# A macaron block on one core: first activations transposed by TensorE, weight groups in alternating PSUM banks

## What was changed

- The first group's fp16 parts are transposed on PE by products with an fp16 identity into the gate and up banks, and ACT copies them to SBUF. DVE computes the first normalised rows; ACT did.
- Weight group 0 is scaled and transposed without its butterfly; DVE takes the sum and difference of the transposed halves. POOL's butterflies of groups 1 to 3 have three buffers and start once both fp16 parts of x are written.
- Groups use banks T and Dn in turn (transposes, then the products into the same pair). Group 1 is transposed after chunk 0; groups 1 and 3 are folded between gate and up of chunks 1 and 4, group 3 transposed between those of chunk 3.
- Group 2 is scaled ahead of chunk 0 and group 3 in it. On even chunks of the first job the gate's products with HI weights come first, and only the last two wait for the LO weights. The down weights are scaled ahead of the chunks, and feta_scales runs in chunk 4 ahead of the last butterfly of the down weights.
- PE multiplies the identity by itself 17 times around the transpose of the small vectors.

```diff
@@ -114,10 +114,12 @@
         warm = sb("warm", [P, 1])
         mone = sb("mone", [P, TT])
 
-        wb = sb("wb", [P, 2, 2, 2, D])
+        wb = sb("wb", [P, 3, 2, 2, D])
+        identh = sb("identh", [P, P], F16)
         wds = sb("wds", [P, 2, 2, NC, P])
         bfl = sb("bfl", [P, 2, 2, SLOT])
         wdT = sb("wdT", [P, 2, SLOT])
+        wT0 = wdT[:, 0]
         rowi = sb("rowi", [P, P], I32)
         coli = sb("coli", [P, P], I32)
         par = sb("par", [P, P], I32)
@@ -167,6 +169,8 @@
         GB = [G[0], G[1], T[0]]
         UB = [U[0], U[1], T[1]]
         LAST = [GB[0], UB[0], GB[1], UB[1]]
+        QB = [T, Dn]
+        XB = [[G[0], G[1]], [U[0], U[1]]]
         TWD = [T[1], T[0], T[1], T[0]]
         HWD = [Dn[0], Dn[1], Dn[0], Dn[1]]
 
@@ -180,7 +184,8 @@
         x_in = [sem(f"x_in{g}") for g in range(NGRP)]
         x0_in = [sem(f"x0_in{h}") for h in range(2)]
         x_out = sem("x_out")
-        xT0_in = sem("xT0_in")
+        x0_T = sem("x0_T")
+        xT0_ready = [sem(f"xT0_ready{h}") for h in range(2)]
         xT_in = sem("xT_in")
         iotas = sem("iotas")
         consts = sem("consts")
@@ -192,7 +197,8 @@
         rinv_ready = sem("rinv_ready")
         w_scaled = sem("w_scaled")
         w_T = sem("w_T")
-        wb_ready = [sem(f"wb_ready{q}") for q in range(NG)]
+        wT0_ready = sem("wT0_ready")
+        wb_ready = sem("wb_ready")
         bfl_ready = sem("bfl_ready")
         w_fold = sem("w_fold")
         whi_ready = sem("whi_ready")
@@ -213,7 +219,6 @@
         feta_ready = sem("feta_ready")
         wdhi_ready = sem("wdhi_ready")
         wdlo_ready = sem("wdlo_ready")
-        scales_ready = sem("scales_ready")
         clip_ready = sem("clip_ready")
         coef_ready = sem("coef_ready")
         w_mix_ready = sem("w_mix_ready")
@@ -252,9 +257,9 @@
 
             eng.wait_ge(wn_in[2 * q + kind], 16)
             src = wn[:, kind, 2 * q:2 * q + 2, :].rearrange("p m (a k) -> p m a k", a=2)
-            dst = wb[:, q % 2, kind].rearrange("p m (a k) -> p m a k", a=2)
+            dst = wb[:, q % 3, kind].rearrange("p m (a k) -> p m a k", a=2)
             for a, op in enumerate((ALU.add, ALU.subtract)):
-                eng.tensor_tensor(dst[:, :, a], src[:, :, 0], src[:, :, 1], op).then_inc(wb_ready[q], 1)
+                eng.tensor_tensor(dst[:, :, a], src[:, :, 0], src[:, :, 1], op).then_inc(wb_ready, 1)
 
         block = ctx.enter_context(nc.Block())
 
@@ -297,19 +302,10 @@
             def transpose_rows(X, slot):
 
                 for h in (HI, LO):
-                    sp.wait_ge(xhl_ready, X * 2 + 2 + h + 1)
+                    sp.wait_ge(xhl_ready, X * 2 + h + 1)
                     sp.dma_start_transpose(xT[:, slot, h].rearrange("p t k s -> p (t k) s"),
                                            xhl[:, h].rearrange("p t d -> p (t d)")).then_inc(xT_in, 16)
 
-            def transpose_first():
-                for h2 in range(2):
-                    for h in (HI, LO):
-                        sp.wait_ge(xhl_ready, 2 * h2 + h + 1)
-                        sp.dma_start_transpose(
-                            xT[:, 0, h, HT * h2:HT * h2 + HT].rearrange("p t k s -> p (t k) s"),
-                            xhl[:, h, HT * h2:HT * h2 + HT].rearrange("p t d -> p (t d)")).then_inc(xT0_in, 16)
-
-            transpose_first()
             for g in range(2, NGRP):
                 sp.dma_start(xs[:, g, :, :], x_d[g]).then_inc(x_in[g], 16)
             for j in range(1, NJ):
@@ -349,9 +345,8 @@
             pool.wait_ge(consts, 3)
             pool.wait_ge(ln_small[PREP], 1)
             pool.tensor_tensor(rstd[:, PREP], ve[:, PREP], mhalf[:, :], ALU.pow).then_inc(ln_small[PREP], 1)
+            pool.wait_ge(xhl_ready, 2)
             for q in range(1, NG):
-                if q >= 2:
-                    pool.wait_ge(w_T, q - 1)
                 for kind in (UP, GATE):
                     w_butterfly(pool, q, kind)
 
@@ -409,42 +404,53 @@
 
         @block.tensor
         def _(pe):
-
-            pe.wait_ge(rows_in, 4 * 16)
-            pe.wait_ge(ident_ready, 1)
-            pe.transpose(G[0][:, 0:NROWS], rows[:, :], ident[0:NROWS, 0:NROWS]).then_inc(rows_T, 1)
+            def rows_transpose():
+                pe.wait_ge(rows_in, 4 * 16)
+                pe.transpose(Dn[0][:, 0:NROWS], rows[:, :], ident[0:NROWS, 0:NROWS]).then_inc(rows_T, 1)
 
             def w_transposes(q):
-                if q >= 1:
-                    pe.wait_ge(bfl_ready, 2 * q)
+                src = wn[:, :, 0:2] if q == 0 else wb[:, q % 3]
+                if q >= 2:
+                    pe.wait_ge(wlo_ready, 2 * (q - 1))
                 for kind in (UP, GATE):
                     for i in range(2):
                         pe.wait_ge(w_scaled, 4 * q + 2 * kind + i + 1)
                         for kb in range(KB):
-                            last = pe.transpose(T[kb][:, (2 * kind + i) * P:(2 * kind + i + 1) * P],
-                                                wb[:, q % 2, kind, i, kb * P:(kb + 1) * P], ident[:, :])
+                            last = pe.transpose(QB[q % 2][kb][:, (2 * kind + i) * P:(2 * kind + i + 1) * P],
+                                                src[:, kind, i, kb * P:(kb + 1) * P], ident[:, :])
                 last.then_inc(w_T, 1)
 
             def w_folds(q):
                 if q == 0:
                     pe.wait_ge(had_ready, 1)
-                if q == NG - 1:
-                    pe.wait_ge(m2d_ready, 1)
+                pe.wait_ge(bfl_ready, 2 * q + 2)
                 for kb in range(KB):
-                    pe.wait_ge(bfl_ready, 2 * q + kb + 1)
-                    if q >= 1:
-                        pe.wait_ge(wlo_ready, 2 * (q - 1) + kb + 1)
-                    pe.matmul(Dn[kb][:, :], had[:, :], bfl[:, q % 2, kb, :], start=True, stop=True).then_inc(w_fold, 1)
+                    pe.matmul(QB[q % 2][kb][:, :], had[:, :], bfl[:, q % 2, kb, :], start=True, stop=True)\
+                      .then_inc(w_fold, 1)
+
+            def x_transposes(h):
+
+                pe.wait_ge(xhl_ready, h + 1)
+                pe.wait_ge(ident_ready, 2)
+                for kb in range(KB):
+                    for t in range(TT):
+                        last = pe.matmul(XB[h][kb][:, t * P:(t + 1) * P], xhl[:, h, t, kb * P:(kb + 1) * P],
+                                         identh[:, :], start=True, stop=True)
+                last.then_inc(x0_T, 1)
+
+            def warm_up(n):
+
+                for _ in range(n):
+                    pe.matmul(U[0][:, 0:P], ident[:, :], ident[:, :], start=True, stop=True)
 
             def mx_transpose():
                 pe.wait_ge(mx_ready, 2)
-                pe.wait_ge(wlo_ready, 2 * (NG - 1))
-                pe.transpose(Dn[0][0:2, 0:P], mx[:, :], ident[:, :]).then_inc(mx_T, 1)
+                pe.wait_ge(wlo_ready, 6)
+                pe.transpose(T[0][0:2, 0:P], mx[:, :], ident[:, :]).then_inc(mx_T, 1)
 
             def mx_broadcast():
                 pe.wait_ge(m2d_ready, 1)
                 pe.wait_ge(consts, 4)
-                pe.wait_ge(bfl_ready, 2 * NG)
                 pe.matmul(T[0][:, 0:2], ones[:, :], m2d[:, :], start=True, stop=True).then_inc(mx_bcast, 1)
 
             def wd_transposes(r):
@@ -472,32 +477,50 @@
                     pe.wait_ge(wdlo_ready, 2 * (r - 1))
                 pe.matmul(HWD[r][:, :], had[:, :], wdT[:, r % 2, :], start=True, stop=True).then_inc(wd_fold, 1)
 
+            def prepare_within(K):
+
+                if K == 1:
+                    w_folds(1)
+                if K == 3:
+                    w_transposes(3)
+                if K == 4:
+                    w_folds(3)
+
             def prepare(K):
 
-                if K % 2 == 0 and K // 2 + 1 < NG:
-                    w_folds(K // 2 + 1)
-                if K in (1, 3):
-                    w_transposes((K + 3) // 2)
+                if K == 0:
+                    w_transposes(1)
+                if K == 1:
+                    w_transposes(2)
+                if K == 2:
+                    w_folds(2)
                 if K == 3:
                     mx_transpose()
-                if K == 5:
+                if K == 4:
                     mx_broadcast()
                 if 5 <= K < 9:
                     wd_transposes(K - 5)
                 if 6 <= K < 10:
                     wd_folds(K - 6)
 
+            BY_KB = [(kb, w, h) for kb in range(KB) for w, h in ((HI, HI), (HI, LO), (LO, HI))]
+            HI_FIRST = sorted(BY_KB, key=lambda step: step[1])
+
             def up_gate(K, c, fs):
                 for kind, banks, freed, done in ((GATE, GB, silu_ready, gate_done), (UP, UB, a32_ready, up_done)):
                     if bank_before(K) is not None:
                         pe.wait_ge(freed, bank_before(K) + 1)
+                    first = K < NC and K % 2 == 0 and kind == GATE
                     n = 0
-                    for kb in range(KB):
```

(116 more changed lines are left out.)

## The computation

```python
def _layernorm(x, axis=-1, eps=1e-05):
    m = jnp.mean(x, axis=axis, keepdims=True)
    v = jnp.var(x, axis=axis, keepdims=True)
    return (x - m) / jnp.sqrt(v + eps)

def ffn(input, SU_ug, SU_dp, Wscale_ug, Wscale_dp, W_up, W_gate, W_down):
    # D = 256, INTER = 1024, SCALE = 64; fwht: normalized Walsh-Hadamard transform of the last dim
    x = fwht(x * SU_ug) / SCALE
    x_up = x @ W_up.T * (Wscale_ug[:INTER] * SCALE)
    x_gate = x @ W_gate.T * (Wscale_ug[INTER:] * SCALE)
    x = jax.nn.silu(x_gate) * x_up
    x = fwht(x * SU_dp) / SCALE
    return x @ W_down.T * (Wscale_dp * SCALE)

# attn: x @ (Wr + Wc) + bias, Wr and Wc triangular decay matrices (computed as two running sums)
# L0_attn_x: (16, 256, 256) float32
x = x + 0.5 * ffn(_layernorm(x), ...)
x = x + attn(_layernorm(x), ...)
x = x + 0.5 * ffn(_layernorm(x), ...)   # the same weights as the first
```

## Where the time went without the edit

| what | value |
|---|---|
| time, median of 3 runs | 545.51 us (545.5 to 545.87) |
| profiled execution: its own time | 547.03 us |
| its span in the profile | 545.2 us |
| PE busy | 523.3 us, 96% |
| DVE, ACT, POOL busy | 370.1, 233.4, 133.2 us |
| chain that ended last, by engine | PE 91%, DVE 5%, ACT 2%, issue 1% |
| PE busy in the first 100 us of the span | 80.87 us |
| PE busy in 70 to 80 us, and in 80 to 100 us | 10.00 us, 20.00 us |

### Its profile

How to read it: one execution, slowest core, us unless ns; L and a number is a source line. 1 busy time by engine, 2 the same in 40 slices (tenths; PEclk the granted TensorE clock), 3 DMA queues, 4 the chain that set the end, 5 groups by cost and what they waited for, 6 DMA issues and landing times.

```text
span 545.2 us, 8123 instructions
## 1 busy us (share of the span) xinstructions
PE 523.3 (96%) x3148; PEld 312.3 (57%) x3148; DVE 370.1 (68%) x671; ACT 233.4 (43%) x402; POOL 133.2 (24%) x156
## 2 busy tenths in 40 slices
PE   2868999999999999999999999999999999999997
PEld 1333456565656565656565656565656565656576
DVE  8757664546897969646796964679795378753432
ACT  4376553434435353433536253443534344343320
POOL 4464710104314152102424110431411043100000
PEclk9999999999999999999999999999999999999999
DMA  8900111010201011020201102030203112040102
GB/s 269 340 8 18 22 21 20 3 37 1 39 1 35 5 20 20 0 40 1 39 1 20 19 1 40 5 75 1 68 10 57 22 40 38 1 78 1 38 2 79
DMA packets 40879, 20.99 MB, mean 39 GB/s; under 512 B 34668, under 2 KB 37512, under 8 KB 40840
## 3 DMA queue, kind: packets, MB, share of 16 engines
q1 hardware_dynamic: 40840, 20.47, 15.2%
HBM read 7.88 MB, written 4.19 MB: 22 GB/s over the span
## 4 chain that ended last, share of the span: by engine, by line
PE 91%; DVE 5%; ACT 2%; issue 1%; POOL 0%; DVEq 0%; ACTq 0%; POOLq 0%
PE Dn L509 29%; PE U L497 20%; PE G L497 20%; PE T L497 19%; PE U L527 1%; PE G L527 1%; DVE rmax L689 1%; ACT wb L572 1%; PE Dn L473 1%; ACT wug L586 1%; DVE a L845 1%; ACT xn L595 0%; DVE xhl L773 0%; PE Dn L437 0%; PE T L462 0%
## 5 line engine op out<-in xcount | busy, mean ns | idle before, releaser
L509 PE MATMUL Dn<-wdn,act 128*128 128x256 f16 x1440 | 176.3, 273 | 0.0
L658 ACT ACTIVATE act<-a 128x512 f16<-128x512 f32 x128 | 80.7, 630 | 202.8 <-DVE a L845 202.8
L509 PEld LDWEIGHTS Dn<-wdn,act 128*128 128x128 f16 x1440 | 140.9, 98 | 41.2
L497 PE MATMUL G<-xT,wug 128*128 128x512 f16 x534 | 130.3, 380 | 1.5 <-DMA xT<-xhl 1.5
L497 PE MATMUL U<-xT,wug 128*128 128x512 f16 x534 | 131.0, 382 | 0.0
L845 DVE SCALAR_TENSOR_TENSOR a<-U,beta,sil 128x512 f32<-128x512 f32 x89 | 66.3, 745 | 94.9 <-PE U L497 68.4
L497 PE MATMUL T<-xT,wug 128*128 128x512 f16 x468 | 107.4, 379 | 0.0
L851 DVE SCALAR_TENSOR_TENSOR act<-act,a 128x512 f16<-128x512 f16 x128 | 102.1, 797 | 0.1
L497 PEld LDWEIGHTS U<-xT,wug 128*128 128x128 f16 x534 | 52.6, 98 | 64.0 <-issue 1.7
L652 ACT ACTIVATE sil<-G,sug 128x512 f32<-128x512 f32 x89 | 60.5, 680 | 56.8 <-PE G L497 51.5
L497 PEld LDWEIGHTS G<-xT,wug 128*128 128x128 f16 x534 | 52.2, 98 | 49.8 <-issue 6.0
(11 more groups left out here) (101 smaller groups left out, 262.7 us busy)
## 6 DMA issues: line engine op xcount, KB each, us to landing
xs<-in_L_attn_x_dram SPq DMA_DIRECT2D x7, 512.0 KB, 6.9
out_dram<-xs SPq DMA_DIRECT2D x14, 256.0 KB, 2.0
wn<-in_L_ffn_W_up_dram SPq DMA_DIRECT2D x4, 256.0 KB, 5.1
wn<-in_L_ffn_W_gate_dram SPq DMA_DIRECT2D x4, 256.0 KB, 5.4
wds<-in_L_ffn_W_down_dram SPq DMA_DIRECT2D x2, 512.0 KB, 7.1
xT<-xhl SPq DMA_TRANSPOSE x34, 3.0
xs<-in_L_attn_x_dram SPq DMA_DIRECT2D x2, 256.0 KB, 2.9
out_dram<-xs SPq DMA_DIRECT2D x4, 128.0 KB, 1.9
```

Source lines behind the costliest of these rows:

```text
L497: mm = pe.matmul(banks[bank_of(K)][:, :], wug[:, kind, w, kb, c * P:(c + 1) * P], xT[:, fs, h, :, kb, :], start=(n == 0), stop=(n == 5))
L509: mm = pe.matmul(Dn[t // 2][:, (t % 2) * D:(t % 2 + 1) * D], act[:, K % RING, a, t * P:(t + 1) * P], wdn[:, c, w, :], start=(c == 0 and t ...
L658: sc.activation(act[:, K % RING, HI, :], a32[:, K % NB, :], ACT.Copy, scale=1.0 / LO_UP)\
```

## Forecast, written ahead of the run

The prediction took TensorE's last release, before the down weights' transposes, to decide: 3.3 us gained less 2.1 us for the scales moves it by -1.2 us, so 545.5 - 1.2 gives about 544.2 us, within 542.5 and 546.0.

## Measured

The kernel now needs 0.9% more time.

The changed kernel takes 550.16 us, the median of 5 runs (549.05 to 552.2), against 545.51 us for the kernel before in the same series (545.16 to 546.13, 5 runs). The ratio is 1.009, with an interval of 1.0073 to 1.0106: slower by 4.65 us, where 544.2 us was forecast. Its runs also lie 3.2 us apart.

A forecast was written before the change was run, and what follows sets the result against it.

The forecast's parts named there:

- the gain of the order: From the head to chunk 5: scaling ahead, alternating banks and TensorE transposes bring chunks and last LO weights 3.3 us earlier.
- the 1.5 us that TensorE waited for the DMA transpose: Head, under the first chunks: TensorE's wait for the DMA transpose of x, 1.5 us, removed by TensorE's own transposes.
- the scales ahead of the last butterfly: Before the down weights' transposes: final scales placed between group 3's LO weights and DVE's last butterfly cost 2.1 us.
- The net of -1.2 us: TensorE's last release, before the down weights' transposes: 3.3 us gained less 2.1 us for the scales, so 1.2 us earlier.
- PE is merely idle longer ahead of it: Ahead of TensorE's last release: the release still comes 1.2 us earlier, with only a longer idle wait before it.
- the same loss again: Behind the last wait: a slower clock, a set of six products at 2.65 us, unchanged by the longer wait.
- The rival named in the prediction: At the last wait: scales cost 3 us against 2 us gained, clock down longer, 546.5 us; no chance of its own.
- the 17 identity products of the change: Head: filler products lie in TensorE's idle time and can only help the first folds; no size given.

## Afterwards

### Why the prediction was wrong

**The main cause.** In the changed kernel TensorE idles ahead of chunk 6 in four stretches of 1.9, 2.4, 3.9 and 3.5 us, and much of the work after them ran at 1.2 GHz instead of 2.4. With those stretches filled by products that nobody reads, sized to end ahead of the wait's release, and no other edit, the changed kernel took 543.78 us (543.72 to 543.81) instead of 550.16: 6.4 us are the clock's. Without the clock's part the change is 1.7 us faster than the kernel before.

How the 5.3 us between the traced executions of the changed kernel, as it is and with the stretches filled, arise, by the start of each stage in us:

| stage | changed | changed, stretches filled | later by |
|---|---|---|---|
| gate of chunk 0 | 19.05 | 17.47 | 1.58 |
| transposes of group 1, behind chunk 0 | 23.16 | 20.06 | 3.10 |
| gate of chunk 4 | 41.49 | 38.18 | 3.31 |
| first transposes of the down weights | 53.73 | 50.12 | 3.61 |
| second ones, behind chunk 6 | 58.47 | 53.17 | 5.30 |

So 3.1 us are lost in the head, where the first folds (the products with the Hadamard matrix) took 3.15 us instead of 1.96 and chunk 0 took 1.75 and 2.77 us instead of 1.46 a set; 0.5 us up to the last wait; and 1.7 us in chunk 6. The median execution is 1.1 us worse than the traced one. That remainder has no trace of its own, but its granted clock is lower (0.984, against 0.988 of the traced one), and over the five runs time rises as the clock falls, to 552.2 us at 0.978. A near kernel shows where it can lie: with the transpose of the maxima moved behind chunk 4's gate, an execution of 551.67 us had folds of group 3 of 3.78 us instead of 1.88 and the pair of chunk 6 at 2.77 and 2.59 us.

**Why the old order was spared.** Its TensorE was at half speed in the head too: the first folds took 3.75 us. But ACT's first eviction there waited for VectorE's last maximum and began at 25.03 us, and at 25.22 with the old kernel's idle stretches filled and the folds at 1.96. The changed kernel took that VectorE work off the path, and ACT waits for TensorE instead, for the transposes of group 1 behind chunk 0; with that the folds and chunk 0, and so their clock, came onto the path. Filling the idle stretches of the old kernel raised its mean granted clock from 0.994 in most runs to 1.0 and left it at 545.79 us, against 545.46 without.

**Right in size, in part for another reason: the gain of the order.** The prediction had the last LO weights 3.3 us earlier. With the clock held they started at 45.65 us against 49.00 before the change, 3.35 us. But the 1.5 us that TensorE waited for the DMA transpose, which the prediction counted among what the change removes, was not on the path of the old order: in its two traces, as it was and with its idle stretches filled, chunk 0 was released at 20.00 and at 21.90 us, and ACT's first eviction began at 25.03 and 25.22 all the same. With the clock held this eviction began at 23.70 in the new order, as VectorE had the maximum for it 1.7 us earlier (22.93 instead of 24.65 us). In the changed kernel as it is the last LO weights started at 49.26: the whole gain had been paid to the clock by then.

**Right, somewhat oversized: the scales ahead of the last butterfly.** 2.1 us were taken, and 1.72 us were measured. The 2.1 us ended with an eviction at 56.65, but that one waited for chunk 6's up products, which ended at 56.61; the last scale had begun at 56.10. The net of -1.2 us at TensorE's last release (51.71 us before) was -1.6 us with the stretches filled (50.12). Putting the scales back behind the butterfly, and nothing else, gave 545.44 us, as much as the whole loss. In its traced execution 1.72 us of that are order, and another 1.72 us come from chunk 6 at full clock behind a wait of 1.8 us instead of 3.5. How far the shorter wait is the reason stays open: the old kernel lost the clock after 1.76 us, and the changed one without its identity products kept it after 3.53 us in its traced execution. Scales put back and stretches filled together were not run; the fastest run with the scales back, 543.37 us at a granted clock of 0.997, is already below every run with the stretches filled alone.

**Wrong: "PE is merely idle longer ahead of it".** So the prediction said of TensorE ahead of its last release, and this is the step that failed. The release was to come 1.2 us earlier and came 2.0 us later, at 53.73 us instead of 51.71, as the idle stretches ahead of the folds, chunk 0 and chunk 4 cost 3.6 us of clock and got no price. Behind the last wait the prediction took the same loss again, and in the two traces that held: chunk 6 took 4.64 us in both. But the traced execution of the old kernel was 1.5 us over its median, so most of its executions probably lacked that loss of 1.7 us. The rival named in the prediction, 546.5 us, put the scales at 3 us, which took 1.72, and the clock behind the last wait alone; most of the loss in the trace lay ahead of it.

With work in the gaps the granted clock is 1.0 up to 500 us and every set there takes 1.46 us; without it 0.50 is granted at 14.0 to 16.6, 20.6 to 23.2 and 41.3 to 44.0 us. The Trainium skill, on the page "TensorE: Matmul & The Clock Gate", section "What's actually happening", says: "the default state is throttled, and activity releases the throttle." The traces agree.

**Neither: the 17 identity products of the change.** The prediction let them only help the first folds. In the traces these took 3.56 us without them and 3.15 with them, but without them the kernel took 549.7 us, a difference that isn't resolved. They stood ahead of the first work, and the clock was lost in the waits that came after.

**Not foreseen: GpSimd beside VectorE.** In the changed kernel the LO part of chunk 1's activations, 0.68 us on chunk 0, took 1.75 us from 38.11 us on, just after GpSimd's butterflies began at 38.04; it lies on the chain to chunk 4. It is as long with the stretches filled (1.75 us), so it is no part of the 6.4 us:

```profile
38.11 1.75 DVE L894 SCALAR_TENSOR_TENSOR act<-act,a 128x512 f16<-128x512 f16 x1
```

```profile
38.04 8.29 POOL L254 TENSOR_TENSOR wds<-wds 128x512 f32<-128x512 f32 x6
```

The Trainium skill, on the page "SBUF — State Buffer", section "SBUF: two separate sides", calls the port pair that the two share an exclusive lock, which a VectorE instruction with two SBUF inputs needs against a GpSimd one that reads SBUF. The stretched instruction reads two tensors from SBUF and is 1.07 us longer, a little under the 1.26 us of the shortest GpSimd butterfly, so the trace agrees; that the lock is the cause is not shown, as no run took GpSimd's work away there.

### What to carry to other kernels

Where TensorE waits for another engine, count the wait twice: once for the order, and once for the products behind it, which took up to 2.77 us a set instead of 1.46. The second count is due where another engine waits for these products: in the old order the slow folds cost nothing, in the new one they did. So a restructuring can be faster in order and slower on the chip, and here the spread of the runs (3.2 us against 0.09 with the stretches filled) was the sign. Work that nobody reads, sized to end just ahead of the release, turned a loss of 4.65 us into a gain of 1.7; oversized by 0.7 to 1.6 us a gap it gave back 3.1 us (546.87 against 543.78).

### What the runs showed of the hardware that was not expected

- The same wait does not always cost the clock. After 3.53 us of idling ahead of chunk 6 the pair of sets took 4.64 us in one execution of the changed kernel and 2.92 us in one of the same kernel without its 17 identity products. After 1.76 us it took 4.64 us in the old kernel, and after 1.81 us 2.92 us in the changed one with the final scales put back.
- The mean granted clock tells the runs of the changed kernel apart (549.05 us at 0.988, 552.2 at 0.978), but not those of the old one: its 30 runs beside the experiments took 544.71 to 546.11 us at 0.993 or 0.994, and 545.25 to 547.16 us at 0.996 or 0.997. So most of the low clock of the old kernel fell where it cost no time; no trace of these runs shows where.
- The granted clock reads 1.00 where the durations say half: before the change the first folds took 3.75 us against 1.88 later, and the window shows

```profile
12.80:16.50 3.70, 3.70 (x4) 1.13 (x4) 3.01 (x5) 0.92 (x3) 3.52 (x5) 1.00 1.20 387
```

  So ahead of the first change on record the duration of a known product is the better witness.
- With its idle stretches filled, at a granted clock of 0.997 to 1.0, the kernel with the DMA transpose in its head still varies by 1.2 us (545.2 to 546.4), and the one with TensorE's transposes by 0.09 us. What varies there is not shown. In the two traces of the old order the DMA transpose released chunk 0 at 20.00 and at 21.90 us, and ACT's first eviction began only 0.2 us later in the second, so this delay of 1.9 us was absorbed.
